# GNN and attention layer: K projected ahead of Q, V's bias added after the division, first loads and V's stores reordered

## The diff under test

K is projected before Q, so the sums of the keys and their reciprocals are made while Q is projected, and the scores of the first two attention steps stand inside Q's last pair. V's bias is no longer added on VectorE block by block: ScalarE reads V from PSUM, and the bias is added to the normalised outputs (the rows of attn sum to 1). V's blocks are stored by ACT's DMA queue, and SyncE's queue loads keys one block earlier. The weights of K and Q are loaded after V's fourth and sixth block. The weights are split ahead of x's first block. ScalarE's factors for the blocks 4 to 9 of x come in two parts. The last two of six zero fills stand after 4 and 8 scatters, and the first 12 scatters use two copies. The outputs' third tile is divided before the counts.

```diff
-        COPY_OF = [0, 1, 0, 1] + [(2, 0, 1)[c % 3] for c in range(EC - 4)]
+        COPY_OF = [0, 1] * 6 + [(2, 0, 1)[c % 3] for c in range(EC - 12)]
+        QK_BANK = [n % 4 for n in range(18)] + [4, 5, 7, 3, 4, 5]
+        KEY_LOAD = {1: 2, 2: 3, 4: 4, 5: 5, 6: 6, 7: 7, 8: 8, 9: 9}
@@ sync
-            for r, w in enumerate((WqT, WkT)):
-                sp.wait_ge(w_lo, r + 1)
-                sp.dma_start(WRAW[r][:, :, :], w_view(w)).then_inc(w_in[2 + r], 16)
...
             for b in range(NB):
-                sp.wait_ge(v_lo, b + 1)
-                sp.dma_start(v_dram[:, :, blk(b)], VV[:, :, b, :].bitcast(F32)).then_inc(v_out, 16)
-                if b >= 2:
-                    load_keys(b)
+                if b in KEY_LOAD:
+                    load_keys(KEY_LOAD[b])
+                if b == 3:
+                    sp.wait_ge(v_lo, b + 1)
+                    load_weight(0, WkT)
+                if b == 5:
+                    sp.wait_ge(v_lo, b + 1)
+                    load_weight(1, WqT)
...
@@ gpsimd
-            for m in range(5):
+            for m in range(4):
                 fill(m)
-            scatter(0)
+            for c in range(4):
+                scatter(c)
+            fill(4)
+            for c in range(4, 8):
+                scatter(c)
             fill(5)
-            for c in range(1, 64):
+            for c in range(8, 64):
                 scatter(c)
@@ scalar
-            xt_high(0)
             act.wait_ge(w_in[0], 16)
             weight_high(0)
+            xt_high(0)
...
+            def store_v(b):
+                act.wait_ge(v_lo, b + 1)
+                act.dma_start(v_dram[:, :, blk(b)], VV[:, :, b, :].bitcast(F32)).then_inc(v_out, 16)
             for b in range(NB):
                 v_high(b)
+                if b >= 2:
+                    store_v(b - 2)
...
-                nc.scalar.activation(ON[0][:, p, c0:c0 + w], OP[:, p, c0:c0 + w], ACT.Copy).then_inc(on_hi, 1)
+            nc.scalar.activation(ON[0][:, p, c0:c0 + w], OP[:, p, c0:c0 + w], ACT.Identity,
+                                 bias=bv_sb[:, p:p + 1]).then_inc(on_hi, 1)
@@ vector
-            xt_low(0)
             weight_low(0)
+            xt_low(0)
             xt_low(1)
             weight_low(1)
...
-            for b in range(NB - 2):
-                if b >= 2:
-                    ve.wait_ge(v_lo, b - 1)
-                v_bias(b)
+            for b in range(NB):
                 h1_bias(b)
                 if b == 1:
                     compare_keys(0)
                 v_low(b)
-                xt_low(b + 2)
+                if b + 2 < NB:
+                    xt_low(b + 2)
                 if b == 0:
-                    ln_factors(4, NB)
-                elif b > 1:
-                    compare_keys(b - 1)
+                    ln_factors(4, 7)
+                elif b == 1:
+                    ln_factors(7, NB)
+                elif b == 2:
+                    compare_keys(1)
+                elif b == NB - 2:
+                    weight_low(2)
+                    compare_keys(b - 2)
+                elif b > 3:
+                    compare_keys(b - 2)
...
+                    if j == 2 * NPAIR - 1 and t < 2:
+                        neg_step(0, t)
...
@@ tensor
-                for n, (ready, used) in enumerate(((v_ps, v_biased), (h1_ps, h1_done))):
+                for n, (ready, used) in enumerate(((v_ps, v_lo), (h1_ps, h1_done))):
...
+                    if j == 2 * NPAIR - 1 and t < 2:
+                        scores(0, t)
...
-                if j > NPAIR:
+                if 1 <= j <= NPAIR:
                     key_sums(j - 1)
-            key_sums(2 * NPAIR - 1)
...
+            spread_sums(2)
             for b in range(4, 8):
...
-                if b == 4:
-                    spread_sums(2)
```

More of the change, by code:

```diff
@@ L101, in gps_layer @@
         var_c = sb("var_c", [P, NB], F32)
-        vecs = sb("vecs", [P, 4 * KC + FC], F32)
-        bq_sb, bk_sb, gamma_sb, beta_sb = (vecs[:, r * KC:(r + 1) * KC] for r in range(4))
-        fb1_sb = vecs[:, 4 * KC:4 * KC + FC]
+        vecs = sb("vecs", [P, 5 * KC + FC], F32)
+        bq_sb, bk_sb, gamma_sb, beta_sb, bv_sb = (vecs[:, r * KC:(r + 1) * KC] for r in range(5))
+        fb1_sb = vecs[:, 5 * KC:5 * KC + FC]
         nbias = sb("nbias", [P, NB], F32)
@@ L370, in _, with load_weight @@
             load_keys(1)
-            for r, w in enumerate((WqT, WkT)):
+            def load_weight(r, w):
                 sp.wait_ge(w_lo, r + 1)
@@ L404, in _ @@
                     load_values(0, 0)
+                sp.wait_ge(qk_lo, NT * (j + 1))
+                pr, d = j % NPAIR, (k_dram if j < NPAIR else q_dram)
+                sp.dma_start(d[0, blk(pr), :], QH[j % 2][:, :].bitcast(F32)).then_inc(qk_out[j % 2], 16)
+                sp.dma_start(d[1, blk(pr), :], QL[j % 2][:, :].bitcast(F32)).then_inc(qk_out[j % 2], 16)
+                for n in range(KEY_V + KEY_QK[j] + 2, min(KEY_V + KEY_QK[j + 1] + 2, KEY_FULL)):
+                    load_keys(n)
             sp.wait_ge(qk_out[0], 32 * NPAIR)
@@ L569, in v_high @@
             def v_high(b):
[L570 to L572 removed]
+                act.wait_ge(v_ps, b + 1)
+                nc.scalar.activation(VV[:, :, b, 0:DH], PS[:, b % 2 + 2, :].rearrange("p (h d) -> p h d", h=H),
                                      ACT.Copy).then_inc(v_hi, 1)
             def x_norm(b):
[L576 removed]
+                act.wait_ge(ln_ready, 1 if b < 4 else 2 if b < 7 else 3)
                 nc.scalar.activation(X[:, b, :], X[:, b, :], ACT.Identity, scale=rstd[:, b:b + 1],
@@ L586, in _ @@
             act.dma_start(e_src[:, :, :], src.rearrange("(k r p) -> r k p", k=KK, p=EP)).then_inc(edge_in, 16)
-            for r, vec in enumerate((bq, bk, gamma, beta, fb1)):
+            for r, vec in enumerate((bq, bk, gamma, beta, bv, fb1)):
                 n = vec.shape[0] // P
                 act.dma_start(vec_rows[r * KC:r * KC + n, :], vec.rearrange("(c p) -> c p", p=P)).then_inc(vec_in, 16)
-            act.dma_start(bv_all[:, :], row_bcast(bv)).then_inc(bias_in, 16)
             act.dma_start(b1_all[:, :], row_bcast(b1)).then_inc(bias_in, 16)
-            xt_high(0)
             act.wait_ge(w_in[0], 16)
             weight_high(0)
+            xt_high(0)
             xt_high(1)
@@ L600, in _ @@
             x_norm(3)
+            def store_v(b):
+                act.wait_ge(v_lo, b + 1)
+                act.dma_start(v_dram[:, :, blk(b)], VV[:, :, b, :].bitcast(F32)).then_inc(v_out, 16)
             for b in range(NB):
                 v_high(b)
+                if b >= 2:
+                    store_v(b - 2)
                 if b + 2 < NB:
                     xt_high(b + 2)
-                if b < 3:
-                    x_norm(2 * b + 4)
-                    x_norm(2 * b + 5)
+                for n in ((4, 5), (6,), (7, 8), (9,))[b] if b < 4 else ():
+                    x_norm(n)
             for n in range(2):
@@ L612, in _ @@
                 weight_high(n + 2)
+                store_v(NB - 2 + n)
             act.wait_ge(vec_done, 1)
@@ L615, in _ @@
             act.wait_ge(xt_ps, NB)
[L616 to L628, removed]
             def exp_step(p, i):
@@ L659, in first @@
                 return type(p) is int and p == 0
+            for j in range(2 * NPAIR):
+                pr = j % NPAIR
+                bias = (bk_sb if j < NPAIR else bq_sb)[:, pr:pr + 1]
+                if j >= 2:
+                    act.wait_ge(qk_out[j % 2], 32 * (j // 2))
+                if 2 <= j <= NPAIR:
+                    act.wait_ge(ks_read, j - 1)
+                if j == NPAIR + 1:
+                    act.wait_ge(ks_ps, 1)
+                for t, (c0, w) in enumerate(TILES):
+                    n = NT * j + t
+                    act.wait_ge(qk_ps, n + 1)
+                    nc.scalar.activation(QF[j % 2][:, c0:c0 + w], PS[:, QK_BANK[n], 0:w], ACT.Relu, bias=bias)
+                    nc.scalar.activation(QH[j % 2][:, c0:c0 + w], PS[:, QK_BANK[n], 0:w], ACT.Relu,
+                                         bias=bias).then_inc(qk_act, 1)
+                    if n == NT * (2 * NPAIR - 1):
+                        exp_step(0, 0)
             def att_steps(p):
-                for i in range(2 * NB):
+                for i in range(0 if p > 0 else 2, 2 * NB):
                     if i > 0:
@@ L701, in _, with on_high @@
             out_step(NPAIR - 1, NB - 1)
-            def on_high(t):
+            def on_high(t, p):
                 c0, w = TILES[t]
-                for p in range(NPAIR):
-                    act.wait_ge(on_f, NPAIR * t + p + 1)
-                    nc.scalar.activation(ON[0][:, p, c0:c0 + w], OP[:, p, c0:c0 + w], ACT.Copy).then_inc(on_hi, 1)
+                act.wait_ge(on_f, NPAIR * t + p + 1)
+                nc.scalar.activation(ON[0][:, p, c0:c0 + w], OP[:, p, c0:c0 + w], ACT.Identity,
+                                     bias=bv_sb[:, p:p + 1]).then_inc(on_hi, 1)
             def project_out(b):
@@ L722, in _ @@
```

(105 more changed lines are left out.)

34 lines of the change are left out of this document (1 added, 33 removed).

## The program it belongs to

```python
xn = _layernorm(x)
q = relu(split_heads(xn @ Wq.T + bq)); k = relu(split_heads(xn @ Wk.T + bk))
v = split_heads(xn @ Wv.T + bv)
attn = softmax(q @ k.T / (k.sum(-1) + EPS))       # each row of attn sums to 1
mix = merge_heads(attn @ v) @ Wo.T + bo
h = xn @ W1 + b1                                  # then agg, batch norm, relu, W2, agg
agg(h) = segment_sum(w[:, None] * h[dst], src)    # a 1250 x 1250 matrix of edge counts, times h
x = x + gnn + mix
x = x + ffn(_layernorm(x))
```

## Baseline

| | before |
|---|---|
| median of 3 runs | 687.95 us |
| the profiled execution's own time | 684.91 us |
| its span | 683.1 us |
| PE (TensorE matmul) busy | 635.3 us, 93% |
| DVE (VectorE) busy | 518.9 us, 76% |
| ACT (ScalarE) busy | 363.4 us, 53% |
| POOL (GpSimd) busy | 372.4 us, 55% |
| mean granted TensorE clock | 0.965 |
| chain that ended last | PE 75%, DVE 16%, issue 3%, ACT 3%, DMA 2% |

### One profiled run, no edit

One profiled execution on the slowest core, in us unless ns is written; L12 is line 12 of the kernel. 1 busy time (PEld: TensorE's weight loads), 2 busy tenths in 40 slices (PEclk: granted clock), 3 DMA queues, 4 the chain that ended last, 5 costly groups with the idle time before them and its releaser, 6 DMA issues.

```text
span 683.1 us, 10274 instructions
## 1 busy us (share of the span) xinstructions
PE 635.3 (93%) x3731; PEld 549.4 (80%) x3731; DVE 518.9 (76%) x1195; ACT 363.4 (53%) x597; POOL 372.4 (55%) x218
## 2 busy tenths in 40 slices
PE   2994989998999999999999999998999979999897
PEld 2873878887899998999899989976787858888774
DVE  6864975533899999998999899978972976465575
ACT  3230244522798888889888888953422233210450
POOL 3146888846678877787878788862229500000000
PEclk9997999996899999999999999999999999999999
DMA  9998869798476554646464711129470000200004
GB/s 314 374 382 226 183 153 274 203 249 233 89 140 124 76 98 75 114 77 110 75 114 55 133 2 3 2 29 375 165 253 0 1 0 1 70 0 1 1 0 150
DMA packets 104230, 84.10 MB, mean 123 GB/s; under 512 B 70461, under 2 KB 83023, under 8 KB 104182
## 3 DMA queue, kind: packets, MB, share of 16 engines
q1 hardware_dynamic: 34834, 72.54, 36.1%
q0 software_dynamic: 68672, 10.23, 13.4%
q10 hardware_dynamic: 676, 0.69, 0.3%
HBM read 54.85 MB, written 28.24 MB: 122 GB/s over the span
## 4 chain that ended last, share of the span: by engine, by line
PE 75%; DVE 16%; issue 3%; ACT 3%; DMA 2%; SPq 1%; ACTq 0%; DVEq 0%
PE PS L1300 15%; PE PS L1375 13%; PE PS L1401 12%; PE PS L1388 12%; PE PS L1561 7%; PE PS L1495 3%; PE PS L1452 3%; PE PS L1531 3%; PE PS L1611 2%; DMA krow<-key_scratch 2%; DVE sn L973 2%; PE PS L1340 2%; DVE pt1l L981 1%; DVE key_eq L867 1%; DVE ln_st L826 1%
## 5 line engine op out<-in xcount | busy, mean ns | idle before, releaser
L525 POOL DMA_INDIRECT count_scratch<-key_val,key_idx x160 | 321.8, 2011 | 89.4 <-DMA count_scratch<-key_val,key_idx 49.1
L973 DVE TENSOR_SCALAR_CACHE_REDUCE sn<-PS,negr 128x1250 f32<-128x1250 f32 x80 | 121.5, 1519 | 19.8 <-PE PS L1375 18.9
L636 ACT ACTIVATE pr<-sn,negmax 128x1250 f32<-128x1250 f32 x80 | 106.7, 1334 | 12.3 <-DVE sn L973 11.9
L1375 PE MATMUL PS<-ks,qs 128*128 128x512 f32 (+1 forms) x480 | 108.9, 363 | 3.8 <-DVE sn L973 3.8
L1388 PE MATMUL PS<-ident,pr 128*128 128x128 f32 x800 | 104.6, 276 | 2.5 <-ACT pr L636 1.7
L1388 PEld LDWEIGHTS PS<-ident,pr 128*128 128x128 f32 x800 | 90.1, 142 | 10.0 <-ACT pr L636 2.5
L1375 PEld LDWEIGHTS PS<-ks,qs 128*128 128x128 f32 x480 | 81.5, 196 | 16.2 <-DVE sn L973 5.0
L646 ACT ACTIVATE pt1h<-PS 128x512 fp32r<-128x512 f32 x80 | 55.0, 701 | 19.6 <-PE PS L1388 19.2
L646 ACT ACTIVATE pt0h<-PS 128x512 fp32r<-128x512 f32 x80 | 55.3, 702 | 16.2 <-PE PS L1388 15.6
L981 DVE TENSOR_TENSOR pt1l<-PS,pt1h 128x512 fp32r<-128x512 f32 x80 | 62.3, 817 | 2.1 <-ACT pt1h L646 2.0
L981 DVE TENSOR_TENSOR pt0l<-PS,pt0h 128x512 fp32r<-128x512 f32 x80 | 62.1, 817 | 0.8 <-ACT pt0h L646 0.8
(11 more groups left out here) (212 smaller groups left out, 1338.0 us busy)
## 6 DMA issues: line engine op xcount, KB each, us to landing
qs<-q_scratch SPq DMA_DIRECT2D x16, 640.0 KB, 6.2
count_scratch<-zeros POOLq DMA_DIRECT2D x6, 1600.0 KB, 13.1
cl<-count_scratch SPq DMA_DIRECT2D x30, 320.0 KB, 5.2
krow<-key_scratch SPq DMA_DIRECT2D x13, 500.0 KB, 5.7
v_scratch<-VV SPq DMA_DIRECT2D x10, 512.0 KB, 5.3
ks<-k_scratch SPq DMA_DIRECT2D x16, 320.0 KB, 7.0
vs<-v_scratch SPq DMA_DIRECT2D x8, 640.0 KB, 4.0
krow_half<-key_scratch SPq DMA_DIRECT2D x14, 250.0 KB, 3.7
```

The costliest lines, as they stand in the source:

```text
L525: nc.gpsimd.indirect_dma_start(out=c_dram[r], out_offset=bass.IndirectOffsetOnAxis(ap=key_idx[0:EP, c:c + 1], axis=0), in_=key_val[0:EP, c ...
L636: nc.scalar.activation(PR[i % 2][:, 0:T], SN[i % 2][:, :], ACT.Exp, scale=-1.0, bias=negmax[:, i % 2:i % 2 + 1], accum_out=rowsum[:, bass. ...
L973: V.tensor_scalar(SN[i % 2][:, :], ps_flat[:, 0:T], negr[:, bass.ds(g, 1)], None, ALU.mult, ALU.min, accum_out=negmax[:, i % 2:i % 2 + 1]) ...
L1375: last = MM(PS[:, t, 0:w], QS[s][:, part, blk(i % NB)], KS[s][:, c0:c0 + w], start=part == 0, stop=part == 1)
```

## Expected

TensorE was taken to bound the kernel, its waits being what could be won: 11.4, about 4, 8 and perhaps 2 us, together about 25, less 4 for late counts: 688 - 21 = 667 us, between 656 and 680.

## Measured

Run time went up by 1.3%.

The changed kernel takes 696.07 us (median of 4 runs, 695.04 to 698.40); the kernel before, run beside it, takes 688.45 us. The ratio is 1.0132, 95% interval 1.0101 to 1.0162: about 9 us slower by that ratio, 29 us over the forecast. The profiled execution of the changed kernel is the slowest of its four (698.4 us), so the two profiles lie 13.6 us apart in span (696.7 against 683.1), more than the medians do.

What follows compares the result with a forecast made beforehand.

Steps and rivals of the forecast that it cites:

- Both waits for low parts of x: Stage one: TensorE's waits for low parts of x blocks, longest 10.1 us; nearly all of 11.4 us to go.
- Splitting the weights earlier: First weights split ahead of x, K's inside V's last block: about 4 of 5.5 us of waits saved.
- the passage to attention: From last key sums to sixth step's scores, 25.9 us: key sums under Q and early scores win 8 of 11 lost.
- The third tile's earlier division: Outputs' third tile divided earlier, before the counts: a gain of perhaps 2 us.
- The scatters start maybe 10 us sooner: Scatter chain starts maybe 10 us earlier, not 25, so counts come late for the aggregation: 4 us taken off the gain.
- The way to a slower end: Late fills and weight loads hit row loads, VectorE stalls, late scatters hold the aggregation: about 692 us; chance of slower 0.04.

## Review

### Why the prediction was wrong

I forecast 667 us, 21 less than before; the changed kernel took 696.07. At 82 us the changed kernel is 10 us ahead, but it loses that and more where attention begins, and two more things hold the end.

**The main cause: a wait for memory that the change moved onto the path.** With step 4 of attention reached at 172.76 us, 6.3 us sooner than before, VectorE stands 10.2 us in front of its first late key comparison. The rows for it lie in the memory of Q's last pair of heads and can be loaded only after that pair is stored, at 166.15 us; the kernel before had its last such store at 156.82. PE stands 9.4 us behind VectorE, and attention ends 5.7 us later than before. With these comparisons moved four steps back, the wait vanished and attention ended 11.5 us sooner; where 16 scatters were left out as well, so that nothing else held the counts back as long, the same move took the kernel from 696.34 to 685.79 us. The store is late because of the scores that the change puts inside Q's last pair: without them it went out at 156.29 us, VectorE waited 2.3 us, and the kernel took 692.46 us.

**Three holds on two chains.** Two chains meet where VectorE first adds the counts, and the later one sets the time. On one stand the end of attention and then the division of the third output tile, which VectorE now does before the counts; it lets them start at 482.13 us. On the other stands the scatters' end (last one issued at 463.21 us, 454.68 before) and the loading of the counts; it would let them start at about 473, an estimate from the 8.9 to 10.3 us that lay between the last scatter and the first addition in three runs where VectorE waited for these loads. So the first chain can give back some 9 us before the scatters hold, and less where they end later still: with the late comparisons moved alone, the last scatter came at 472.76 and the kernel took 695.04 us. With 16 of the 160 scatters left out alone it took 696.34 us, with the third tile put back alone 693.96. The first two together leave 685.79, all three 679.16 us, 17 us under the changed kernel and 1.1% under the kernel before. Leaving the same scatters out of the kernel before changed nothing measurable (ratio 0.9988, interval 0.9958 to 1.0018), so the work left out is no gain in itself there. How fast a kernel that counts all edges would be with the other two edits was not run.

Step by step:

- *Both waits for low parts of x, 11.4 us, go.* Right: 1.4 us of them is left, and the second stage starts 10.2 us sooner.
- *Splitting the weights earlier saves about 4 us.* It netted nothing: the first product starts at 13.02 us in place of 15.12, but at V's end PE waits 4.9 us for V's last low part where it had waited 2.2 for split weights, because VectorE does the weights' low parts and eight key comparisons (2.36 + 0.59 + 1.44 us in the chain) ahead of it.
- *Of the 11 us lost in the passage to attention, 8 are won back by key sums under Q and early scores.* This is the step that failed. I counted PE's work and did not ask what VectorE would find there. The 11 us were not all waiting either: in the kernel before PE waited only 3.8 us there for VectorE, while the first three scores took 2.33 to 2.49 us, at a granted clock of 0.50 to 0.53, where I had priced them at 1.15. Early scores are worth nothing (step 6's minimum at 179.46 us without them, 179.74 with them and no wait), and they delay the store on which the rows' memory hangs. Where 8 us were to come, 15.8 went: 10.2 ahead at 82 us became 5.6 behind at step 6. Counted from the second stage's start, the way to step 6 took 93.7 us before, 109.5 after and 98.6 without the early scores, so 10.9 of the 15.8 are theirs, with the wait that they cause. The other 4.9 were not isolated; 2.3 us of waiting for the rows and some 3 us of a lower clock behind the key sums (see the last section) are in them.
- *The third tile's earlier division gives perhaps 2 us.* Wrong sign: with the other two holds out of the way it costs 6.6, since the counts queue behind it on VectorE.
- *The scatters start maybe 10 us sooner and take 4 us back.* They do hold the counts where attention ends sooner, but the chain was mispriced: the fourth scatter starts 12.6 us sooner (45.06 us against 57.63), and from it to the last one 418 us pass in place of 397. Without the early scores VectorE waited 4.2 us for the counts to be loaded; with the late comparisons moved it waited 10.8, and leaving 16 scatters out of that kernel took it from 695.04 to 685.79 us. So the scatters take back 4 to 9 us, part of it a delay that showed with that edit only.
- *The way to a slower end: late scatters hold the aggregation at about 692 us.* Half of it. The scatters do end later, and held the kernel at 695.04 us once the late comparisons were moved; in the changed kernel itself they hold nothing (696.34 us with 16 left out), and the stall of VectorE comes from the late keys' rows in attention and not from the first ones in stage one.

Two things stay open. Why the scatters run later was not isolated: their order put back alone left the last one at 461.96 us, and they waited 61.7 us for earlier ones to land (49.1 before). The whole lag is there at the 64th scatter (225.20 us against 216.56), so its cause lies ahead of it; other traffic there is a guess. V's stores on ACT's queue, which landed in 8.6 us in place of 5.3, were not undone by themselves.

### What to carry to other kernels

When a change brings an engine to some point sooner, list everything that the engine will find there, and ask for each load when its memory comes free and what it is queued behind: here 10 us won became a wait of 10.2 us. Several chains of nearly equal length that end at one place must be priced by the latest and not by a sum, and they are found only by removing them together; here single removals gave at most 4 us by the times, and three together 17. Work moved into a stage that ends in a release (a store, a buffer) delays the release by its own length and by the waits that come with it: here two scores of 3.7 us moved a store by 9.9.

### What the runs showed of the hardware

Behind sets of 20 narrow matmuls, the key sums with two output columns, PE's granted clock can fall although PE is busy all the time. From the kernel after, one stretch a line: us, busy times of PE, PE's loads, DVE, ACT, POOL, then granted clock, DMA share, GB/s.

```profile
95.00:100.00 5.00, 5.00 (x35) 4.57 (x34) 2.07 (x9) 3.28 (x6) 3.93 (x2) 1.00 0.99 287
100.00:105.00 5.00, 5.00 (x22) 4.18 (x22) 3.05 (x20) 0.00 (x0) 4.09 (x2) 0.69 0.93 285
...
110.00:115.00 5.00, 5.00 (x26) 4.29 (x26) 0.78 (x2) 0.64 (x2) 4.39 (x3) 0.71 0.72 245
...
120.00:125.00 5.00, 5.00 (x36) 4.57 (x35) 3.27 (x18) 1.25 (x3) 4.39 (x3) 1.00 0.56 184
...
130.00:135.00 5.00, 5.00 (x27) 4.28 (x27) 3.76 (x20) 0.56 (x2) 4.07 (x3) 0.76 0.72 248
```

The sets at 99.02 and 109.76 us are followed by stretches at 0.69 and 0.71, part of them at 1.2 and part at 2.4 GHz, and the products behind each took 8.61 and 8.64 us; behind the set at 120.53 the clock stayed at 1.00 and the same products took 7.04. Behind the fourth, at 129.52, it fell to 0.76. So a set that takes 2.13 us can cost 1.6 more behind it. Both kernels have four such sets, but in the kernel before the last two stand behind the last product of the stage; of the other two one was followed by 8.64 us and one by 7.02. Three slowed products against one come to some 3 us, a small part of what was lost.

A wait costs more than its length, too. After PE's 6.17 us ahead of the aggregation the clock reads 0.54 for a stretch:

```profile
500.00:505.00 5.00, 3.23 (x9) 2.71 (x10) 4.79 (x13) 0.00 (x0) 1.99 (x2) 0.54 0.89 292
505.00:510.00 5.00, 5.00 (x27) 4.25 (x26) 4.83 (x11) 1.95 (x3) 0.98 (x1) 1.00 1.04 402
```

The second matmul behind that wait took 0.63 us; in the kernel before, where PE had waited only 0.89 us there, the same one took 0.40. This is part of why the distance to the kernel before grows from 7 us at the aggregation's start to 11 at the second layer. Behind the next wait it grows to 13.6: the second layer's products after PE's last wait among them, in the chain of the kernel before and of the kernel after, are

```profile
563.03 17.31 PE PS L1531 x75
```

```profile
574.03 19.96 PE PS L1539 x75
```

From 575 to 580 us the clock reads 0.53 in the kernel after; PE had waited 3.2 us just ahead of these products, and 1.6 in the kernel before, where the clock behind it read 1.00.
